# Expert stage of a language-model tower: exponential moved to GpSimd, early gelu table, shares turned between ups, last sums by TensorE, stores by chunk

### What is the reference?

```
h = h + experts(layernorm(h))          # E = 8, K = 2, D = 64, H = 128
  xn = layernorm(x) * gamma + beta
  logits = xn @ Wr + br
  top_vals, top_idx = top_k(logits, K)
  w = softmax(top_vals)                # two values: 1/(1+exp(gap)), exp(gap)/(1+exp(gap)), gap = top2 - top1
  w_full = sum over k of w * one_hot(top_idx, E)
  for e in range(E):
      h = gelu(xn @ W1[e] + b1[e])     # "up", 64 -> 128
      y_e = h @ W2[e] + b2[e]          # "down", 128 -> 64
      y = y + y_e * w_full[..., e]
```

### What does the change do?

The exponential of the gap is computed by GpSimd as e to the power of the gap, and ScalarE loads the gelu table right behind the norm. TensorE issues six ups in a row without the eight filling matmuls of `keep_busy`, then the first down; it spreads the shares of the first experts between further ups, so that the ups run eight units' halves ahead of the downs instead of four. A down waits until its PSUM bank has been read by the product (`m_gated`), not until the addition is done (`m_added`). For the last expert the addition to `hres` is left out on VectorE: TensorE multiplies `hres` and then `y_part` by the identity into the same PSUM bank, which turns and adds them. The stores go out chunk by chunk.

```diff
+import math
...
@@ -239,6 +240,7 @@
         top_i = sb("top_i", [P, NT, 8], U32)
         top_f = sb("top_f", [P, NT, 2])
         gap = sb("gap", [P, NT])
+        euler = sb("euler", [P, NT])
         gap_e = sb("gap_e", [P, NT])
         den = sb("den", [P, NT])
         w_1 = sb("w_1", [P, NT])
@@ -358,6 +360,8 @@
         m_gelu = sem("m_gelu")
         m_down = sem("m_down")
         m_added = sem("m_added")
+        m_gated = sem("m_gated")
+        euler_set = sem("euler_set")
         final_turned = sem("final_turned")
         final_tok = sem("final_tok")
         stored = sem("stored")
@@ -492,11 +496,13 @@
                 for half in range(HALVES):
                     sp.dma_start(wide[half * D:(half + 1) * D, k * COLS:(k + 1) * COLS],
                                  share_dram[half, k + SPREAD // NCH, :].partition_broadcast(D)).then_inc(share_in[k], 16)
-            sp.wait_ge(final_tok, NCH)
-            for half in range(HALVES):
-                sp.dma_start(out[0, half * COLS:(half + 1) * COLS, :].rearrange("(j p) d -> p j d", p=P),
-                             out_tok[:, :, half * D:(half + 1) * D]).then_inc(stored, 16)
-            sp.wait_ge(stored, 16 * HALVES)
+            for c in range(NCH):
+                sp.wait_ge(final_tok, c + 1)
+                for half in range(HALVES):
+                    at = half * COLS + c * CH
+                    sp.dma_start(out[0, at:at + CH, :].rearrange("(j p) d -> p j d", p=P),
+                                 out_tok[:, 4 * c:4 * c + 4, half * D:(half + 1) * D]).then_inc(stored, 16)
+            sp.wait_ge(stored, 16 * HALVES * NCH)
 
 
         @block.gpsimd
@@ -523,10 +529,14 @@
                     pool.wait_ge(f_summed, i * NG + (g + 1))
                     nc.gpsimd.tensor_tensor(f_rstd_sb[:, g, :], f_sumsq[:, g, :], minus_half[:, :], ALU.pow).then_inc(f_rstd, 1)
 
+            nc.gpsimd.memset(euler[:, :], math.e).then_inc(euler_set, 1)
             for b in range(4):
                 pool.wait_ge(d_kv_ready, b + 1)
                 nc.gpsimd.tensor_tensor(kd_tok[:, 4 * b:4 * b + 4, :], kv_tok[:, 4 * b:4 * b + 4, 0:D],
                                         k_decay[:, :].unsqueeze(1).broadcast_to([P, 4, D]), ALU.mult).then_inc(d_kd_ready, 1)
+            pool.wait_ge(euler_set, 1)
+            pool.wait_ge(gap_ready, 1)
+            nc.gpsimd.tensor_tensor(gap_e[:, :], euler[:, :], gap[:, :], ALU.pow).then_inc(gap_exped, 1)
 
 
         @block.tensor
@@ -908,7 +918,7 @@
             def down(v):
                 e = v // NCH
                 if v >= 2:
-                    pe.wait_ge(m_added, v - 1)
+                    pe.wait_ge(m_gated, v - 1)
                 pe.wait_ge(m_gelu, 2 * v + 2)
 
                 for half in range(HALVES):
@@ -916,36 +926,47 @@
                               moe_h[(2 * v + half) % 8])
                 last.then_inc(m_down, 1)
 
-            for u in range(4):
-                up(u)
-            keep_busy(6, 8)
-            for u in range(4, 6):
-                up(u)
+            def ups(*which):
+                for u in which:
+                    if u < len(units):
+                        up(u)
+
+            def spread_share(v):
+                c = v % NCH
+                if v >= NCH:
+                    pe.wait_ge(share_w_ready, v - NCH + 1)
+                mm(bank(6 + c), C("pick_first")[0:HALVES * E, v // NCH * P:(v // NCH + 1) * P], chunk(share_T, c)[0:HALVES * E, :]) \
+                    .then_inc(share_w_ps, 1)
+
+            ups(0, 1, 2, 3, 4, 5)
+            pe.wait_ge(gap_ready, 1)
             down(0)
-            for u in range(6, 8):
-                up(u)
+            ups(6, 7)
             down(1)
             pe.wait_ge(share_ready, 1)
             for j in range(NB):
                 last = nc.tensor.transpose(ps[0:HALVES * E, 6 + j // 4, (j % 4) * P:(j % 4 + 1) * P],
                                            share[:, 2 * j:2 * j + 2, :].rearrange("p h e -> p (h e)"), C("ident"))
             last.then_inc(share_turned, 1)
+            ups(8, 9)
             pe.wait_ge(share_T_ready, NCH)
-            for v in range(SPREAD):
-                c = v % NCH
-                if v >= NCH:
-                    pe.wait_ge(share_w_ready, v - NCH + 1)
-                mm(bank(6 + c), C("pick_first")[0:HALVES * E, v // NCH * P:(v // NCH + 1) * P], chunk(share_T, c)[0:HALVES * E, :]) \
-                    .then_inc(share_w_ps, 1)
+            spread_share(0)
+            spread_share(1)
+            ups(10, 11)
+            spread_share(2)
+            spread_share(3)
             for v in range(2, E * NCH):
                 down(v)
-                for u in (2 * v + 4, 2 * v + 5):
-                    if u < len(units):
-                        up(u)
+                ups(2 * v + 8, 2 * v + 9)
             for c in range(NCH):
-                pe.wait_ge(m_added, (E - 1) * NCH + c + 1)
+                pe.wait_ge(m_added, (E - 2) * NCH + c + 1)
                 for j in range(4 * c, 4 * c + 4):
-                    last = nc.tensor.transpose(ps[:, c, (j % 4) * P:(j % 4 + 1) * P], hres[:, j * P:(j + 1) * P], C("ident"))
+                    mm(ps[:, c, (j % 4) * P:(j % 4 + 1) * P], hres[:, j * P:(j + 1) * P], C("ident"), j % 4 == 0, False, skip_group_check=True)
+            for c in range(NCH):
+                pe.wait_ge(m_gated, (E - 1) * NCH + c + 1)
+                for j in range(4 * c, 4 * c + 4):
+                    last = mm(ps[:, c, (j % 4) * P:(j % 4 + 1) * P], y_part[:, c, (j % 4) * P:(j % 4 + 1) * P], C("ident"), False, True,
+                              skip_group_check=True)
                 last.then_inc(final_turned, 1)
 
 
@@ -1124,8 +1145,7 @@
 
 
             ln(3 + 2 * LAYERS, twice=True)
-            act.wait_ge(gap_ready, 1)
-            A_(gap_e[:, :], gap[:, :], ACT.Exp).then_inc(gap_exped, 1)
+            nc.scalar.preload_act_table(ACT.Gelu)
             for u in range(E * NCH * HALVES):
                 e, v = u // (NCH * HALVES), u // HALVES
                 act.wait_ge(m_up, u + 1)
@@ -1135,7 +1155,8 @@
                 if u == 7:
                     act.wait_ge(share_turned, 1)
                     A_(chunk(share_T, 0)[0:HALVES * E, :], bank(6)[0:HALVES * E, :], ACT.Copy).then_inc(share_T_ready, 1)
-                    for w in range(SPREAD):
+                if u in (9, 11):
+                    for w in (u - 9, u - 8):
                         act.wait_ge(share_w_ps, w + 1)
                         A_(share_w[w], bank(6 + w % NCH), ACT.Copy).then_inc(share_w_ready, 1)
             for c in range(NCH):
@@ -1495,10 +1516,12 @@
                 else:
                     dve.wait_ge(share_in[e - SPREAD // NCH], 16 * HALVES)
                     gate = share_wide[v - SPREAD]
-                order.did(STT(y_part[:, v % 2, :], bank(4 + v % 2), W("moe_b2")[:, e:e + 1], gate, ALU.add, ALU.mult))
-                order.wait()
                 if v >= 2:
                     dve.wait_ge(m_added, v - 1)
+                STT(y_part[:, v % 2, :], bank(4 + v % 2), W("moe_b2")[:, e:e + 1], gate, ALU.add, ALU.mult).then_inc(m_gated, 1)
+                if e == E - 1:
+                    continue
+                dve.wait_ge(m_gated, v + 1)
                 TT(chunk(hres, c), chunk(hres, c), y_part[:, v % 2, :], ALU.add).then_inc(m_added, 1)
 
 
```

### Where does the old version spend its time?

One profiled execution on the slowest core, in us unless ns is written; L12 is line 12 of the kernel. 1 busy time (PEld: TensorE's weight loads), 2 busy tenths in 40 slices (PEclk: granted clock), 3 DMA queues, 4 the chain that ended last, 5 costly groups with the idle time before them and its releaser, 6 DMA issues.

```text
span 534.0 us, 9647 instructions
## 1 busy us (share of the span) xinstructions
PE 471.1 (88%) x2864; PEld 291.4 (55%) x2864; DVE 337.4 (63%) x892; ACT 332.2 (62%) x888; POOL 150.7 (28%) x157
## 2 busy tenths in 40 slices
PE   2699989888789789787899999999999999988995
PEld 2443435542432533532789898898989745553221
DVE  2267643552642733624898999989999756834574
ACT  1034664347546455465999999999999771035453
POOL 5700303000000000000577676777777511000000
PEclk9999999979989889789999999999999999898899
DMA  6468100000000000000000000000000000000721
GB/s 248 111 184 263 45 2 0 1 17 1 15 17 15 0 17 15 0 0 1 1 0 0 0 0 0 0 0 0 0 0 0 0 1 2 2 0 1 185 56 41
DMA packets 13329, 16.59 MB, mean 31 GB/s; under 512 B 3120, under 2 KB 12144, under 8 KB 13056
## 3 DMA queue, kind: packets, MB, share of 16 engines
q1 hardware_dynamic: 12656, 15.00, 10.1%
q10 hardware_dynamic: 144, 1.22, 0.6%
q0 software_dynamic: 512, 0.13, 0.2%
HBM read 15.70 MB, written 0.66 MB: 31 GB/s over the span
## 4 chain that ended last, share of the span: by engine, by line
issue 45%; PE 22%; POOL 21%; DVE 4%; ACT 3%; DMA 2%; POOLq 1%; ACTq 0%
PE ps L535 22%; POOL f_rstd_sb L524 18%; POOL ids L506 3%; DMA ids<-id_table,idx 1%; ACT squares L977 1%; POOL wide L516 1%; DVE space L1158 1%; ACT logs L982 1%; DMA idx<-token_idx 1%; POOLq L523 1%; DVE x L1152 0%; DVE space L1152 0%; POOLq L521 0%; DVE act_h L1152 0%; DVE space L1155 0%
## 5 line engine op out<-in xcount | busy, mean ns | idle before, releaser
L524 POOL TENSOR_TENSOR f_rstd_sb<-f_sumsq,minus_half 128x4 f32<-128x4 f32 x120 | 120.8, 1007 | 210.3 <-DVE f_sumsq L1390 210.3
L535 PE MATMUL ps<-ct,space 128*128 128x128 f32 x480 | 89.6, 310 | 4.2 <-ACT space L1072 1.6
L1158 DVE SCALAR_TENSOR_TENSOR space<-ps,f_c_gain,space 128x128 f32<-128x128 f32 x240 | 73.2, 347 | 17.8 <-ACT space L1062 10.9
L535 PEld LDWEIGHTS ps<-ct,space 128*128 128x128 f32 x480 | 66.7, 188 | 16.9 <-ACT space L1072 10.3
L535 PE MATMUL ps<-f_w,space 128*128 128x128 f32 x480 | 73.2, 275 | 0.0
L1072 ACT ACTIVATE space<-space 128x128 f32<-128x128 f32 x240 | 68.2, 310 | 2.8 <-DVE space L1158 0.4
L535 PEld LDWEIGHTS ps<-f_w,space 128*128 128x128 f32 x480 | 63.1, 192 | 0.0
L1067 ACT ACTIVATE f_squares<-ps 128x128 f32<-128x128 f32 x240 | 61.5, 277 | 0.3 <-PE ps L535 0.3
L1062 ACT ACTIVATE space<-ps,f_c 128x256 f32<-128x256 f32 x120 | 55.3, 461 | 3.8 <-PE ps L535 1.2
L761 PE MATMUL ps<-ct,space 128*128 128x128 f32 x240 | 52.1, 299 | 1.2 <-DVE space L1152 1.2
L1152 DVE TENSOR_TENSOR space<-ps,f_rstd_sb 128x256 f32<-128x256 f32 x120 | 49.8, 415 | 0.8 <-POOL f_rstd_sb L524 0.8
(11 more groups left out here) (238 smaller groups left out, 706.7 us busy)
## 6 DMA issues: line engine op xcount, KB each, us to landing
space<-id_dram SPq DMA_DIRECT2D x5, 768.0 KB, 6.3
wide<-share_dram SPq DMA_DIRECT2D x12, 256.0 KB, 6.5
wide<-id_dram SPq DMA_DIRECT2D x3, 768.0 KB, 11.1
ct<-consts ACTq DMA_DIRECT2D x1, 1192.0 KB, 5.9
wt<-weights SPq DMA_DIRECT2D x1, 1150.0 KB, 8.6
la<-layer_a SPq DMA_DIRECT2D x4, 225.5 KB, 2.6
lb<-layer_b SPq DMA_DIRECT2D x4, 194.5 KB, 2.4
space<-id_dram SPq DMA_DIRECT2D x3, 256.0 KB, 4.3
```

The costliest lines, as they stand in the source:

```text
L524: nc.gpsimd.tensor_tensor(f_rstd_sb[:, g, :], f_sumsq[:, g, :], minus_half[:, :], ALU.pow).then_inc(f_rstd, 1)
L535: return nc.tensor.matmul(o, l, r, start=start, stop=stop, **kw)
L1158: return V.scalar_tensor_tensor(out=o, in0=a, scalar=s, in1=b, op0=op0, op1=op1)
```

### How fast was the old version?

| | us |
|---|---|
| median of 3 runs (lowest, highest) | 538.25 (536.74, 538.54) |
| the profiled execution: its time, its span | 536.17, 534.0 |
| span: busy PE, DVE, ACT, POOL | 471.1, 337.4, 332.2, 150.7 |
| chain of waits: TensorE without a break from 494.20 us | 30.30 |
| POOL power, 128x4 f32, mean of 120 | 1.007 |
| store of `out`, two transfers of 256 KB, median from issue to landing | 3.0 |
| last ScalarE copy ends, span ends | 529.84, 534.0 |

### What was expected?

The prediction took the expert stage as bound by TensorE. From 538.25 us it took 7.8 for earlier copies and 0.8 for stores by chunk, and added 1.2 for a clock dip: 530.9 us, range 527.5 to 535.5.

### Did it help?

New time over old: 0.994, so faster.

| | before | after |
|---|---|---|
| median of 20 runs each, us (lowest, highest) | 538.3 (535.1, 543.48) | 535.37 (531.0, 537.17) |
| ratio after to before (95% interval) | | 0.994 (0.9917 to 0.9964) |
| profiled execution: time, span, us | 536.17, 534.0 | 536.78, 534.6 |

The changed kernel is 0.6% faster, 2.9 us by the medians; 7.4 us were forecast. The profiled executions themselves do not show it: the one of before was 2.1 us quicker than its median, the one of after 1.4 us slower. So I compare the stage alone, from the start of the first up until the end of the last ScalarE copy.

What follows compares the result with a forecast made beforehand.

Steps and rivals of the forecast that it cites:

- Bound by TensorE, 2.07 us a unit: Expert stage: TensorE sets the time, 2.07 us a unit; VectorE needs 0.75 + 0.69 us of that and waits otherwise.
- The start: Start of expert stage: with the table loaded early, first gelu at about 482.5 us, shares at 488.1 to 489.3.
- The spreads: After the shares: transposes, the copy, four spreads and four ups set between them end near 494.3 us.
- The last sums: Stage's end: last product near 520.7 us, final matmul group 0.7, copy 0.6; copies end at 522.0 instead of 529.84.
- The clock: TensorE's granted clock: sum at full clock, but one of two half-speed dips should remain, adding 1.2 us.
- the ten units behind them: After the spreads and ups: ten full units make 20.7 us, to 515.0 us.
- the last four units: Stage's end: last four downs go at VectorE's pace of 1.5 us; last product ends near 520.7 us.
- The stores: Kernel's end: storing by chunk leaves half the bytes for the end, about 0.8 us less.
- The way to slower: Bound stretch: without filling matmuls, 1.2 GHz holds some 20 us, costing about 10 us: 539.7 us; slower given 0.04.

### Why was the prediction right in direction and wrong in size?

The forecast was 530.9 us, 7.4 us less than before; measured were 535.37 us and 2.9 us less.

**Main cause.** What made the kernel faster is the early gelu table, with the exponential moved to GpSimd so that ScalarE is free for it. That part alone in the kernel before brought the expert stage from 47.96 to 44.48 us and the whole time to 0.990 of before (0.9851 to 0.9949). With that part undone in the changed kernel the stage grew from 46.20 to 50.10 us, and nothing of the gain was left: 1.0023 (0.9989 to 1.0058). About half of the 3.5 us is TensorE's wait for the first gelu (1.8 us at full clock). The other half is the stretch of low clock that came behind that wait: 3.4 us at 1.2 GHz, which cost 1.7 us. Both profiles without the early table have it, and none of the six with the early table.

**Where the rest of the change went.** The steps add up, each from a pair of profiles; the whole times are too close to confirm the small ones. The start: -3.5 us. The turned order of ups and spreads, with the filling matmuls left out and the PSUM banks released earlier: from 44.48 us with the start alone to 45.56 us with all but the last sums by TensorE, +1.1 us; at full clock it gains 0.6 us, but the low clock behind the spreads lasts 6.8 instead of 3.4 us and takes 1.7 us back. The last sums by TensorE: from 45.56 to 46.20 us, +0.6 us. So the stage is 1.8 us shorter. (Without the early table the same rest lengthens the stage by 2.1 us, from 47.96 to 50.10 us, so the steps hang on their order by 0.4 us.) Storing by chunk: 3.38 instead of 4.16 us from the last copy to the end, -0.8 us. Together -2.5 us beside the measured -2.9. The forecast had the direction, and three terms of its sum were mis-sized, as told below.

**Bound by TensorE, 2.07 us a unit: right.** The forecast counted the stage as TensorE's work. At full clock the units of the changed kernel still follow each other at that pace (from 511.13 to 513.20 us), and VectorE waits 0.59 us in each. An engine that is bound from the first up on can gain only what it lost to waits. That the lead of eight instead of four ups had nothing left to hide is argued from this; no run changed the lead alone. It fits that with the early table undone in the changed kernel TensorE waited 2.15 us for the first gelu, and the stage was no shorter at full clock than before (45.0 and 44.6 us).

**The start: right.** The forecast let the gelu table load early, and had the first gelu 0.6 us and the transposes 6.2 to 7.4 us behind the first up. The gelu came 1.16 us behind it, the transposes 6.6. The power on 16 elements took 2.90 us, inside the 1 to 4 us allowed, and held VectorE for 0.16 us.

**The spreads: mis-sized.** The spreads are the four matmuls that spread the shares of the first two experts over the partitions. I gave a matmul 0.52 us, which is the pace of ups and downs, where the two matmuls of a pair are placed on different halves of the array (two in 1.04 us). A spread has no partner on another half: two took 1.98 us. The four cost 4.0 us instead of 2.1, 1.9 us missed. The cost is measured; that the placement makes it is read from the kernel, and no run placed a spread otherwise.

**The last sums: mis-sized, and the sign of the step with it.** The forecast had TensorE add and turn the last expert's output in the place of VectorE, with 0.7 us for the final matmuls and 0.6 for the copy, 1.3 us behind VectorE's last product. It took 3.50 us, 2.2 us more. A product with the identity in f32 is two matmul instructions for each 128x128 block, 16 instructions in 2.05 us for the eight blocks of `hres` and 16 in 1.95 us for those of `y_part`; a transpose is one, four in 0.66 us. The `hres` products also stand in TensorE's order behind the last down, so those for `y_part` could begin only at 528.63, 0.9 us after VectorE was done. With additions and transposes put back, last product to last copy took 2.07 us and the stage was 0.64 us shorter.

**The clock: far too small.** I reckoned at full clock and added 1.2 us for one dip. The changed kernel's stage holds 6.8 us at 1.2 GHz in both its profiles, worth 3.4 us. Twelve filling matmuls between the ups removed it all and made the stage 1.67 us shorter, with 1.6 us more work: 3.3 us by that measurement. That is 2.1 to 2.2 us more than forecast.

These three misses are 1.9, 2.2 and 2.2 us, 6.3 us in all. At full clock three stretches went better than forecast: what stands from the first up to the end of the spreads beside the spreads themselves (0.8 us less), the ten units behind them (20.5 instead of 20.7 us) and the last four units (5.3 instead of 5.7 us). What is left, 4.9 us, is the stage's miss: from the first up to the last copy 41.3 us forecast with the dip, 46.2 measured. The stores were forecast well (0.8 us).

**The way to slower** that I named, 20 us at 1.2 GHz for want of the filling matmuls, did not come. The low time was 6.8 us, and with the filling matmuls put back where they had been it was the same.

### What carries over to other kernels?

Price a matmul by how it is placed: a pair on two halves of the array shares the time that a lone one takes in full, and an f32 product with the identity costs more than a transpose (here 0.25 and 0.17 us for a 128x128 block), so adding in PSUM can be expected to pay only where TensorE has time to spare ahead of the last input. A table load in front of a bound engine can be worth more than its own length: here 1.28 us of load and the exponential ahead of it were worth 3.5 us of the stage, as a stretch of low clock went with the wait. Sum a stage once at full clock and once with the low stretches of the profile, and compare stages rather than single spans: the work ahead of this stage, which no edit was meant to speed up or slow down, ended up to 5.5 us earlier or later from profile to profile.

### What did the runs show of the hardware?

GpSimd's power takes 1.007 us for 128x4 elements and 2.90 us for 128x16: an estimate from these two sizes is 0.38 us and 0.158 us more for each element of a partition. In the changed kernel TensorE was busy without a break from the first up on, and the clock still fell to 1.2 GHz at 498 us and stayed there up to 505 us (2.00 us busy in each window of 2.00). From 492.6 us until it fell the engine had run f32 matmuls on 64 rows (the ups) and on 16 rows (the spreads). With four bf16 matmuls of 128 rows ahead of each of the ups 8, 10 and 12 it stayed at 2.4 GHz, in one profile. So the busy share of a window did not tell whether the clock would hold.
